# Exp table load in the conditions, row maxima over four fronts, and projections and weight splits spread over two periods

## The chip, the cores and the metric

The kernel runs on one core of one Trainium2 chip. The metric is the device time of one launch in microseconds. Three runs of the kernel before gave 354.13, 354.77 and 354.81 us, median 354.77 us.

## The reference

Input x is (8 batches, 256 tokens, 256 features) in float32. Two layers follow, both conditioned on a vector per batch.

1. An adapter with generated weights: `Wd_b = Wd + 0.1 * (h Wdd^T + bdd)` and the same for `Wu_b`, one pair for each batch; then `x + relu(x Wd_b^T + bd) Wu_b^T + bu`. Generating the weights reads 16 MB of Wdd and Wdu.
2. A transformer block. A condition vector (two SiLU layers) is split in g1, b1, g2, b2, a1, a2. Layer norm, `h = norm(x) * g1 + b1`, q, k, v from one product, attention with 16 heads of 16 over 256 tokens with softmax, output product, `x + o * a1`; then layer norm, `* g2 + b2`, an MLP of width 1024 with tanh-gelu, and `x + y * a2`.

All large products are kept near float32 by splitting each operand in a high and a low part (`_hi`, `_lo`, fp32r) and adding three products: hi*hi, hi*lo, lo*hi. So an operand of such a product costs a rounding copy on ScalarE ("high") and a subtraction on VectorE or GpSimd ("low").

## The kernel before

All engines have their own instruction list, written out by hand; semaphores connect them. Each engine works strictly through its list, so a wait holds everything behind it.

**Conditions.** The generated weights stream through a ring (`delta_chunk`, PE), are copied by ScalarE (`copy_delta`), transposed and added to the base by VectorE. In between stand two SiLU layers. The Exp table of ScalarE is first loaded after the last front.

**Fronts.** Six fronts, b = 0 to 5, make layer norm, h1 and q, k, v of batch b, each working ahead: front b transposes h1 of batch b+1, runs `up(b+2)` and `down(b+3)` of the adapter, and projects q, k, v of batch b (`project_q`, `project_k`, `project_v`, 12 matmuls in two tiles per q, k or v). ScalarE writes the high parts and copies v; VectorE does x1_sum, statistics (`stats1`), `norm1` and the low parts (`q_low`, `k_low`); GpSimd does 1/sqrt, the bias and `h1T_low`. Fronts 3 to 5 also hold the row maxima of batch 0: a `max_pair` on PE (4 matmuls) makes two heads' scores, VectorE's `row_max` (L742) reduces each. There are 3, 3 and 2 pairs in these fronts. After front 5, `negmax_transpose(0)` turns the 16 rows of maxima, ScalarE copies them (`copy_negmax`), and SP's queue writes them into `q_stack` (L261). On that queue `save(5)`, which waits for `k_low(5)` and writes q and k of batch 5 to DRAM, is ahead of it.

**Periods.** Eight periods, i = 0 to 7. In a period PE walks n = 0, 2, ..., 14: a `score_pair` of batch i (q and k stacked so that the negated row maximum is added by the product), from n = 4 on a `max_pair` of batch i+1, at n = 6, 10, 14 the products with v of the set before (`values`); exps go to three PSUM banks in turn, so score pair n waits for exp n-2. Later it issues `o_transpose`, `negmax_transpose(i+1)`, `o_back`, `project_o` and the MLP of batch i-1 (`mlp_in`, `mlp_out`). The rows of q and k of batch i+2 are fetched by SP (`stack`) once period i's scores are done: q rows, then the negmax rows of batch i+1, then k rows. `h2_transpose(i-1)` at n = 2 (n = 4 in period 1) needs the layer norm that follows `project_o(i-1)`; ScalarE's `h2T_high` follows exp 3.

Batches 6 and 7 have no front. Period 0 holds, on PSUM bank ACC, q of 6 (n = 0), k of 6 (n = 4), v of 6 (n = 8), q of 7 (n = 12); k and v of 7 follow in its tail around `o_back(0)`. h1 of batch 7 is transposed behind the fronts and both its copies are made by ScalarE, followed by the high part of wf1 in one copy of 2048 columns and the Exp table. The high part of wf2 is made in period 0 in four quarters, behind exps 3, 7, 11, 15. GpSimd makes the low parts (`weights_low`, L369) of wf1 and wf2 in period 0. The first gelu (period 1) waits for them (`w_lo` 3) as its output tiles lie on the raw weights.

Of the kernel before, what the change touches and what calls it, by code (L numbers as in the profile page):

```python
# [31 lines left out]
FRONTS = 6  # L32

# [28 lines left out]
def build(nc, x_tok, x_feat, cols_in, hbd_in, ident_in, base_in, small_w, wc_in, wqkv_in, wf1_in, wdelta_in,  # L62
          wf2_in, wo_in, rows_in, bcrow_in, out):
    ctx = ExitStack()
    with ctx:
# [164 lines left out]
        def _(sp):  # L230
# [100 lines left out]
            for i in range(B):  # L331
                if i == 1:
                    for p in range(2):
                        sp.wait_ge(qk_saved[p], 16 * (FRONTS // 2))
                if i == FRONTS - 2:
                    sp.wait_ge(qk_late_saved, 16 * 2)
# [10 lines left out]
                if i == 0:  # L347
                    save(B - 2)
                    save(B - 1)
# [6 lines left out]
        def _(pool):  # L356
# [77 lines left out]
            for b in range(FRONTS):  # L434
# [5 lines left out]
                if b == 3:  # L440
                    weights_low(0, wo, wo_f)
            h1T_low(B - 1)

            for i in range(B):
# [12 lines left out]
        def _(act):  # L457
# [80 lines left out]
            def h2T_high(a, banks=H2):  # L538
                act.wait_ge(h2tr_done, a + 1)
                high_of(h2T[0], banks, a, M_G2, M_B2, a + 2).then_inc(h2T_hi, 1)  # L540
# [35 lines left out]
            act.activation(s2[:, :, :], z2[:, :, :], ACT.Silu).then_inc(act_cond, 1)  # L576
            for n in range(3, NCHUNK // 2):
# [13 lines left out]
            for b in range(FRONTS):  # L591
# [4 lines left out]
                if b >= 1:  # L596
                    q_high(b)
                    k_high(b)
# [73 lines left out]
        def _(dve):  # L672
# [60 lines left out]
            def h2T_whole(a, banks=H2):  # L733
# [3 lines left out]
                whole_of(h2T_f, banks, a, M_G2, M_B2, a + 2).then_inc(h2T_f_ready, 1)  # L737
# [92 lines left out]
            k_low(0)  # L830
            for b in range(FRONTS):
                first = 6 * (b - 3)
                if b + 2 < B:
                    x1_sum(b + 2)
                    stats1(b + 2)
                if 3 <= b <= 5:
                    row_max(0, first, M_BANKS[:2])
                    row_max(0, first + 1, M_BANKS[:2])
                if b >= 1:
                    q_low(b)  # L840
                if b + 2 < B:
                    norm1(b + 2)
                if 3 <= b <= 5:
                    row_max(0, first + 2, M_BANKS[:2])
                    row_max(0, first + 3, M_BANKS[:2])
                if b >= 1:
                    k_low(b)
                if b == 0:
# [4 lines left out]
                if 3 <= b <= 4:  # L853
                    row_max(0, first + 4, M_BANKS[:2])
                    row_max(0, first + 5, M_BANKS[:2])

            for i in range(B):
# [5 lines left out]
                for n in range(NH):  # L863
# [4 lines left out]
                    if i == 0 and n == 9:  # L868
                        q_low(B - 1, ACC)
# [41 lines left out]
        def _(pe):  # L911
# [45 lines left out]

            def h1_transpose(b):
                pe.wait_ge(h1_ready, b + 1)
                if b == 0:  # L960
                    transpose_apart((B_H1, M_BANKS[1]), h1[0]).then_inc(h1tr_done, 1)
# [452 lines left out]
```

## Time and profile before

| | |
|---|---|
| median of 3 runs | 354.77 us |
| the profiled execution's own time | 355.27 us |
| span of its trace | 353.5 us |
| mean granted TensorE clock | 0.966 |
| PE busy | 313.0 us (89%) |
| VectorE busy | 206.6 us (58%) |
| ScalarE busy | 209.3 us (59%) |
| GpSimd busy | 105.1 us (30%) |
| DMA queue q1, share of 16 engines | 52.4% |

The span is cut into 40 slices on the page; one is 8.84 us. The fronts run from about 60 to 110 us. Period 0 begins at 115.65 us, period 1 at 146.07 us, period 2 at 177.90 us; periods 2 to 6 take about 26.3 us each. The granted clock is a share of full speed: 1.00 is 2.4 GHz, 0.50 is 1.2 GHz.

### The profile page before, as it was taken

The page shows a single profiled execution, that of the slowest core. Times are in us where ns is not written, and L with a number is a line of the kernel's source. Part 1 is how long each engine was busy: PE and PEld are TensorE (multiplying, and loading weights), DVE is VectorE, ACT ScalarE, POOL GpSimd, SP SyncE. Part 2 cuts the span into 40 slices and gives each one's busy share as a digit, 9 for nine tenths or more (in the row PEclk, how much of TensorE's full clock was granted, in tenths as well). Part 3 has the DMA queues.
Part 4 walks back from the last instruction along what each step waited for, and adds up shares of the span by engine and source line. Part 5 has one row for each costly group of instructions (what it writes and reads, how often), then busy time and mean ns, then how long its engine had stood idle before and what let it go on. Part 6 is the DMA issues. An engine that isn't in the chain of part 4 may idle for free.

```text
span 353.5 us, 6655 instructions
## 1 busy us (share of the span) xinstructions
PE 313.0 (89%) x2624; PEld 241.0 (68%) x2624; DVE 206.6 (58%) x414; ACT 209.3 (59%) x416; POOL 105.1 (30%) x92
## 2 busy tenths in 40 slices
PE   0698687999994898679999999999999999999996
PEld 0223136888883776446976976977977977966896
DVE  0023116766994267556778778778778778731743
ACT  0312014566657574454976976976976976976661
POOL 4000234555533605150044044044044044044130
PEclk9999999999999599958999999999999999999999
DMA  6999999499997005832724715615715711001000
GB/s 256 425 425 420 410 407 419 196 143 285 150 372 307 2 0 92 196 135 52 105 27 109 110 23 117 104 22 118 109 18 124 104 15 59 4 2 60 2 32 30
DMA packets 18079, 52.89 MB, mean 150 GB/s; under 512 B 2928, under 2 KB 5360, under 8 KB 14464
## 3 DMA queue, kind: packets, MB, share of 16 engines
q1 hardware_dynamic: 18048, 52.47, 52.4%
q8 instruction: 21, 0.34, 0.5%
q14 instruction: 10, 0.08, 0.1%
HBM read 41.82 MB, written 10.50 MB: 148 GB/s over the span
## 4 chain that ended last, share of the span: by engine, by line
PE 74%; DMA 9%; ACT 7%; DVE 6%; SPq 2%; issue 2%; POOL 0%; ACTq 0%; DVEq 0%
PE PS L917 35%; PE PS L1067 9%; PE PS L1052 7%; PE PS L1164 5%; PE PS L1033 5%; DMA ring<-wdelta_in 4%; ACT h2T_hi L475 2%; PE PS L941 2%; DMA base<-base_in 2%; PE PS L932 2%; PE PS L948 2%; PE PS L1077 2%; ACT probs L622 2%; DMA k_stack<-qk_scr 2%; PE PS L955 1%
## 5 line engine op out<-in xcount | busy, mean ns | idle before, releaser
L742 DVE TENSOR_REDUCE negmax<-PS 128x2 f32<-128x512 f32 x128 | 82.4, 686 | 18.5 <-PE PS L1033 15.9
L622 ACT ACTIVATE probs<-PS 128x512 f32<-128x512 f32 x128 | 69.4, 596 | 30.7 <-PE PS L1052 29.8
L1052 PE MATMUL PS<-q_stack,k_stack 49*128 49x256 f32 x256 | 34.4, 349 | 11.2 <-DMA q_stack<-negmaxT 5.1
L359 POOL TENSOR_TENSOR rs<-ve,neghalf 128x2 f32<-128x2 f32 x16 | 13.4, 840 | 94.1 <-DVE ve L686 93.4
L917 PE MATMUL PS<-wf_hi,g_hi 128*128 128x256 f32 x128 | 38.8, 303 | 0.0
L1052 PEld LDWEIGHTS PS<-q_stack,k_stack 49*128 49x128 f32 x256 | 20.6, 198 | 26.6 <-ACT probs L622 14.6
L1164 PE MATMUL PS<-ring,hbd 128*32 128x512 f32 x128 | 26.3, 762 | 13.7 <-DMA base<-base_in 10.7
L917 PE MATMUL PS<-h2T_hi,wf_hi 128*128 128x256 f32 x124 | 38.3, 309 | 0.0
L917 PE MATMUL PS<-wf_lo,g_hi 128*128 128x256 f32 x128 | 36.2, 283 | 0.0
L1067 PE MATMUL PS<-probs,v_all 128*32 128x256 f32 x512 | 36.0, 401 | 0.2 <-ACT probs L622 0.2
L917 PE MATMUL PS<-wf_hi,g_lo 128*128 128x256 f32 x128 | 36.1, 282 | 0.0
L917 PE MATMUL PS<-h2T_lo,wf_hi 128*128 128x256 f32 x124 | 35.1, 283 | 0.0
L917 PE MATMUL PS<-h2T_hi,wf_lo 128*128 128x256 f32 x124 | 35.0, 282 | 0.0
L1033 PE MATMUL PS<-k_stack,q_stack 48*128 48x256 f32 x256 | 29.5, 311 | 1.9 <-DVE negmax L742 1.5
L548 ACT ACTIVATE gelu_f<-PS,cols 128x256 f32<-128x256 f32 x64 | 26.4, 464 | 3.2 <-PE PS L1123 3.0
L1033 PEld LDWEIGHTS PS<-k_stack,q_stack 48*128 48x128 f32 x256 | 20.9, 198 | 10.4 <-DVE negmax L742 9.0
L674 DVE TENSOR_TENSOR g_lo<-gelu_f,g_hi 128x512 fp32r<-128x512 f32 x32 | 21.9, 688 | 8.7 <-ACT g_hi L557 8.7
L917 PEld LDWEIGHTS PS<-wf_hi,g_hi 128*128 128x128 f32 x128 | 24.3, 190 | 3.4 <-DVE g_lo L674 0.2
L782 DVE SCALAR_TENSOR_TENSOR w_ad<-PS,base 128x512 f32<-128x512 f32 (+1 forms) x9 | 8.5, 961 | 30.3 <-PE PS L1173 26.8
L917 PEld LDWEIGHTS PS<-h2T_hi,wf_hi 128*128 128x128 f32 x124 | 23.7, 191 | 2.5 <-DVE negmax L742 1.0
L366 POOL TENSOR_TENSOR X<-X,rows 128x512 f32<-128x512 f32 x8 | 10.2, 1272 | 50.7 <-DMA rows<-rows_in 37.7
L917 PEld LDWEIGHTS PS<-wf_lo,g_hi 128*128 128x128 f32 x128 | 24.5, 191 | 0.0
(125 smaller groups left out, 685.9 us busy)
## 6 DMA issues: line engine op xcount, KB each, us to landing
ring<-wdelta_in SPq DMA_DIRECT2D x16, 1024.0 KB, 16.3
qk_scr<-qk_parts SPq DMA_DIRECT2D x7, 1024.0 KB, 8.5
q_stack<-qk_scr SPq DMA_DIRECT2D x48, 128.0 KB, 4.7
k_stack<-qk_scr SPq DMA_DIRECT2D x48, 128.0 KB, 5.3
wf_f<-wf_in SPq DMA_DIRECT2D x2, 1024.0 KB, 12.9
a<-a_scr SPq DMA_DIRECT2D x8, 256.0 KB, 3.3
out<-X SPq DMA_DIRECT2D x7, 256.0 KB, 2.6
wc<-wc_in SPq DMA_DIRECT2D x1, 1024.0 KB
```

The costliest lines, as they stand in the source:

```text
L359: pool.tensor_tensor(rs[:, :], ve[:, :], neghalf[:, :], ALU.pow).then_inc(rs_ready, 1)
L366: pool.tensor_tensor(X[:, b], X[:, b], each_tile(rows[:, 0, :]), ALU.add).then_inc(xb_ready, 1)
L548: last = act.activation(gelu_f[:, f, :], PS[:, f1_bank(c, m), f % 2 * P:(f % 2 + 1) * P], ACT.Gelu_apprx_tanh, bias=column(C_BF1 + f))
L622: act.activation(probs[s % 2][:, j].rearrange("p t q -> p (t q)"), bank(S_BANKS[n % 3]), ACT.Exp, scale=DH ** -0.5).then_inc(exp_done, 1)
L674: return dve.tensor_tensor(lo, x, hi.bitcast(FP32), ALU.subtract)
L742: dve.tensor_reduce(negmax[:, :, r * NE * G + e * G + g], bank2(banks[n % len(banks)]), AX.X, ALU.max, negate=True).then_inc(sm_read, 1)
L782: dve.scalar_tensor_tensor(w_ad[:, :, c0:c0 + nc_].rearrange("p b c -> p c b"), at_.rearrange("p (c b) -> p c b", b=B), DELTA_SCALE, base[ ...
L917: m = pe.matmul(out_, lhs[a], rhs[c], start=first and i == 0 and a == c == 0, stop=last and i == n - 1 and a == 1, **kw)
L1033: m = pe.matmul(PS[:, banks[(n + r) % len(banks)], t * P:(t + 1) * P], q_stack[b % 2][row:row + MROW, e, g, t * 128:(t + 1) * 128], k_stac ...
L1052: m = pe.matmul(PS[:, S_BANKS[(n + r) % 3], t * P:(t + 1) * P], k_stack[i % 2][row:row + MROW + 1, e, g, t * 128:(t + 1) * 128], q_stack[i ...
L1067: m = pe.matmul(PS[32 * j:32 * j + 32, VAL, s % 2 * P:(s % 2 + 1) * P], v_all[:, i, t, c:c + 32], probs[s % 2][:, j, t, :], start=t == 0, ...
L1164: m = pe.matmul(PS[to:to + 32, b2 % 2, :], hbd[:, k, :], data[:, k, j, :], start=k == 0, stop=k == KH - 1)
```

## The change

- **Exp table.** ScalarE loads it with a dummy exp in the conditions, behind the second SiLU; the load behind the fronts is dropped.
- **Row maxima of batch 0.** A table `EARLY_MAX` gives for each front the pair at each of three places: one pair at the end of front 2, three in front 3, three in front 4, one in front 5. `negmax_transpose(0)` stands between `project_q(5)` and `project_k(5)`, `copy_negmax(0)` between `q_high(5)` and `k_high(5)`.
- **Last h1.** `h1_transpose(7)` writes two banks, ScalarE makes the high part and VectorE the whole, at once.
- **Batches 6 and 7.** `project_q(6)` comes before period 0; k of 6 goes in two tiles to n = 2 and 4 of period 0, v of 6 to n = 8 and 12; q of 7 goes to the tail of period 0 (one tile ahead of `negmax_transpose(1)`, one behind `o_back(0)`), k of 7 after it, v of 7 to n = 0 and 2 of period 1. `save(7)` moves behind a wait of SP's period 1.
- **Weight splits.** High part of wf1 in four quarters behind exps 3, 7, 9, 11 of period 0, high part of wf2 behind exps 7, 9, 11, 13 of period 1; the low part of wf2 on GpSimd moves to period 1.
- **Period 1.** `h2T_high(0)` follows exp 5, not 3; the two tiles of `mlp_in(0, 0)` go to n = 8 and 12; they wait for wf1's low part alone, `mlp_out(0, 0)` for wf2's.

```diff
+EARLY_MAX = {2: {2: 0}, 3: {0: 2, 1: 4, 2: 6}, 4: {0: 8, 1: 10, 2: 12}, 5: {0: 14}}
...
                 if i == 1:
                     for p in range(2):
                         sp.wait_ge(qk_saved[p], 16 * (FRONTS // 2))
+                    save(B - 1)
...
                 if i == 0:
                     save(B - 2)
-                    save(B - 1)
...
                 base_of(i)
                 if i == 0:
                     weights_low(1, wf1, wf1_f)
+                if i == 1:
                     weights_low(2, wf2, wf2_f)
                 residual_end(i)
...
             act.activation(s2[:, :, :], z2[:, :, :], ACT.Silu).then_inc(act_cond, 1)
+            act.wait_ge(pool_init, 2)
+            table(ACT.Exp)
...
                     q_high(b)
+                    if b == FRONTS - 1:
+                        copy_negmax(0)
                     k_high(b)
...
-                if b == 5:
-                    copy_negmax(0)
-            h1T_high(B - 1)
-            weights_high(wf1, wf1_f, ld_wf1)
-            act.wait_ge(pool_init, 2)
-            table(ACT.Exp)
+            act.wait_ge(h1tr_done, B)
+            act.wait_ge(v_done, B - 2)
+            high_of(h1T[1][0], (B_H1, B_DN), B - 1, M_G1, M_B1, 2).then_inc(h1T_hi, 1)
+            q_high(B - 2, ACC)
...
-                    if n == 3 and i >= 1:
+                    if i >= 1 and n == (5 if i == 1 else 3):
                         h2T_high(i - 1)
...
-                    if i == 0 and n == 1:
-                        q_high(B - 2, ACC)
-                    if i == 0 and n == 9:
+                    if i == 0 and n == 13:
                         copy_v(B - 2, ACC)
-                    if i == 0 and n == 13:
-                        q_high(B - 1, ACC)
-                    if i == 0 and n % 4 == 3:
-                        weights_high(wf2, wf2_f, ld_wf2, n // 4, 4)
+                    if i == 0 and n in (3, 7, 9, 11):
+                        weights_high(wf1, wf1_f, ld_wf1, (3, 7, 9, 11).index(n), 4)
+                    if i == 1 and n == 3:
+                        copy_v(B - 1, ACC)
+                    if i == 1 and n in (7, 9, 11, 13):
+                        weights_high(wf2, wf2_f, ld_wf2, (n - 7) // 2, 4)
                 copy_o(i, 1)
                 if i == 0:
                     copy_negmax(1)
+                    oT_high(0)
+                    q_high(B - 1, ACC)
                     k_high(B - 1, M_BANKS[1])
-                    oT_high(0)
-                    copy_v(B - 1, M_BANKS[2])
...
+            def early_max(b, place_):
+                if place_ in EARLY_MAX.get(b, ()):
+                    n = EARLY_MAX[b][place_]
+                    row_max(0, n, M_BANKS[:2])
+                    row_max(0, n + 1, M_BANKS[:2])
...
+            dve.wait_ge(h1tr_done, B)
+            dve.wait_ge(h1T_lo, B - 1)
+            whole_of(h1T_f, (B_H1, B_DN), B - 1, M_G1, M_B1, 2).then_inc(h1T_f_ready, 1)
...
                 if i == 0:
                     oT_low(0)
-                    k_low(B - 1, M_BANKS[1])
+                    q_low(B - 1, ACC)
                     residual(0)
                     stats(0, X[:, 0], x2_ready, bn2, bns2_ready, mv2, st2_ready, ve2, ve2_ready)
+                    k_low(B - 1, M_BANKS[1])
...
+                early_max(b, 0)
                 project_q(b)
+                if b == FRONTS - 1:
+                    negmax_transpose(0)
                 project_k(b)
+                early_max(b, 1)
                 project_v(b)
                 if b + 3 < B:
                     down(b + 3)
+                early_max(b, 2)
             h1_transpose(B - 1)
+            pe.wait_ge(x1_ready, B)
+            project_q(B - 2, ACC)
...
-                    if i == 0 and n == 0:
-                        project_q(B - 2, ACC)
-                    if i == 0 and n == 4:
-                        pe.wait_ge(q_lo, B - 1)
-                        project_k(B - 2, ACC)
-                    if i == 0 and n == 8:
-                        pe.wait_ge(k_lo, B - 1)
-                        project_v(B - 2, ACC)
-                    if i == 0 and n == 12:
-                        pe.wait_ge(v_ready, B - 1)
-                        project_q(B - 1, ACC)
+                    if i == 0 and n in (2, 4):
+                        if n == 2:
+                            pe.wait_ge(q_lo, B - 1)
+                        project_k(B - 2, ACC, (n // 4,))
+                    if i == 0 and n in (8, 12):
+                        if n == 8:
+                            pe.wait_ge(k_lo, B - 1)
+                        project_v(B - 2, ACC, (n // 12,))
+                    if i == 1 and n in (0, 2):
+                        if n == 0:
+                            pe.wait_ge(q_lo, B)
+                        project_v(B - 1, ACC, (n // 2,))
...
+                    if i == 1 and n in (8, 12):
+                        if n == 8:
+                            pe.wait_ge(v_ready, B)
+                        mlp_in(a, 0, n // 12)
...
                 if i == 0:
+                    pe.wait_ge(v_ready, B - 1)
+                    project_q(B - 1, ACC, (0,))
                     negmax_transpose(1)
+                    o_back(0)
+                    project_q(B - 1, ACC, (1,))
                     project_k(B - 1, M_BANKS[1])
-                    o_back(0)
-                    project_v(B - 1, M_BANKS[2])
                     project_o(0)
```

## Rows read from the trace of the kernel before

**Rows 1.** The page, 40 slices: granted TensorE clock in tenths.

```profile
PEclk9999999999999599958999999999999999999999
```

**Rows 2.** By stage: us, busy us (x) PE, PEld, DVE, ACT, POOL; clock, DMA, GB/s.

```profile
115.65:139.04 23.39, 21.37 (x184) 16.10 (x184) 12.77 (x22) 14.50 (x31) 8.73 (x3) 0.80 0.13 26
139.04:146.07 7.03, 5.39 (x43) 4.98 (x43) 3.58 (x9) 2.60 (x7) 1.29 (x1) 1.00 0.77 117
146.07:151.25 5.18, 3.38 (x20) 2.11 (x20) 2.49 (x8) 2.17 (x4) 1.97 (x2) 0.76 1.04 300
151.25:168.04 16.79, 14.84 (x130) 9.58 (x131) 10.76 (x18) 9.25 (x17) 3.93 (x4) 0.67 0.27 74
181.13:194.56 13.43, 13.28 (x152) 9.39 (x153) 11.43 (x19) 9.31 (x17) 5.25 (x5) 1.00 0.33 75
```

**Rows 3.** Chain of waits, fronts to period 0: start us, us, what.

```profile
86.39 0.43 PE PS L1033 x4
...
109.64 0.79 DVE qk_parts L697 x2
...
115.65 0.80 PE PS L1052 x4
116.45 2.87 PE PS L917 x12
```

**Rows 4.** Busy time by stage, around the two falls of the clock.

```profile
110.50:114.66 4.16, 0.02 (x1) 0.00 (x0) 0.00 (x0) 4.08 (x6) 2.09 (x3) 1.00 0.66 266
114.66:124.90 10.24, 8.56 (x42) 7.40 (x43) 2.17 (x4) 5.58 (x12) 6.31 (x3) 0.50 0.01 2
...
146.00:148.80 2.80, 1.35 (x12) 0.92 (x12) 1.88 (x7) 2.08 (x4) 0.70 (x1) 1.00 1.07 183
148.80:162.45 13.65, 11.28 (x79) 6.94 (x76) 7.46 (x14) 7.10 (x14) 5.20 (x5) 0.50 0.32 133
```

**Rows 5.** Instructions in order of time, VectorE, 105 to 139 us: start us, us, what.

```profile
105.74 1.28 DVE L742 TENSOR_REDUCE negmax<-PS 128x2 f32<-128x512 f32 x2
...
120.21 0.88 DVE L697 SCALAR_TENSOR_TENSOR qk_late<-PS,cols,qk_late 128x256 fp32r<-128x256 f32 x2 [9.79 <-ACT qk_late L483]
...
125.71 0.88 DVE L697 SCALAR_TENSOR_TENSOR qk_late<-PS,cols,qk_late 128x256 fp32r<-128x256 f32 x2 [2.44 <-ACT qk_late L483]
...
134.23 0.88 DVE L697 SCALAR_TENSOR_TENSOR qk_parts<-PS,cols,qk_parts 128x256 fp32r<-128x256 f32 x2 [1.20 <-ACT qk_parts L483]
135.03 4.01 DVE L742 TENSOR_REDUCE negmax<-PS 128x2 f32<-128x512 f32 x6
```

**Rows 6.** Instructions in order of time, ScalarE.

```profile
29.81 0.60 ACT L565 ACTIVATE dtmp<-PS 128x512 f32<-128x512 f32 x1 [1.82 <-PE PS L1164]
...
106.86 0.84 ACT L483 ACTIVATE qk_parts<-PS,cols 128x256 fp32r<-128x256 f32 x2 [0.60 <-PE PS L917]
...
114.30 1.28 ACT L543 ACT_TABLE_LOAD   x1
...
126.52 0.65 ACT L518 ACTIVATE wf_hi<-wf_f 128x512 fp32r<-128x512 f32 x1
```

**Rows 7.** Chain of waits, period 0 to period 1.

```profile
131.71 1.64 PE PS L917 x12
...
143.66 5.67 DMA k_stack<-qk_scr
...
149.37 0.80 PE PS L1033 x4
```

**Rows 8.** Instructions in order of time, GpSimd: low part of wf2.

```profile
135.77 4.56 POOL L369 TENSOR_TENSOR wf_lo<-wf_f,wf_hi 128x2048 fp32r<-128x2048 f32 x1 [14.66 <-ACT wf_hi L518]
```

**Rows 9.** Instructions in order of time, ScalarE, end of period 2.

```profile
188.36 1.08 ACT L622 ACTIVATE probs<-PS 128x512 f32<-128x512 f32 x2
...
195.27 0.82 ACT L548 ACTIVATE gelu_f<-PS,cols 128x256 f32<-128x256 f32 x2
```

**Rows 10.** Instructions in order of time, PE: first pair of period 2.

```profile
177.90 0.50 PE L1052 MATMUL PS<-q_stack,k_stack 49*128 49x256 f32 x4
```

More of the change, by code:

```diff
@@ L539, in h2T_high @@
                 act.wait_ge(h2tr_done, a + 1)
-                high_of(h2T[0], banks, a, M_G2, M_B2, a + 2).then_inc(h2T_hi, 1)
+                high_of(h2T[0], banks, a, M_G2, M_B2, a + 3).then_inc(h2T_hi, 1)
             def table(func):
@@ L867, in _ @@
                         k_low(B - 2, ACC)
-                    if i == 0 and n == 9:
-                        q_low(B - 1, ACC)
                     if n == 5 and i >= 2:
@@ L956, in transpose_apart, with early_max @@
                 return m
+            def early_max(b, place_):
+                if b == 2 and place_ == 2:
+                    pe.wait_ge(dve_cond, 4)
+                if place_ in EARLY_MAX.get(b, ()):
+                    max_pair(0, EARLY_MAX[b][place_], M_BANKS[:2])
             def h1_transpose(b):
@@ L961, in h1_transpose @@
                     transpose_apart((B_H1, M_BANKS[1]), h1[0]).then_inc(h1tr_done, 1)
+                    return
+                if b == B - 1:
+                    pe.wait_ge(h1T_f_ready, b)
+                    pe.wait_ge(relu_ready, B)
+                    transpose_apart((B_H1, B_DN), h1[1]).then_inc(h1tr_done, 1)
                     return
@@ L969, in project_tile, with project_q @@
                              [(pair(wqkv, full, k, c), pair(h1T[b % 2], full, k, full)) for k in range(KT)])
-            def project_q(b, at_=B_Q):
+            def project_q(b, at_=B_Q, tiles=range(G)):
                 pe.wait_ge(h1T_hi, b + 1)
@@ L976, in project_q @@
                     pe.wait_ge(q_lo, b)
-                project_tile(b, 0, at_, 0)
-                project_tile(b, 0, at_, 1).then_inc(q_done, 1)
+                for g in tiles:
+                    m = project_tile(b, 0, at_, g)
+                if g == G - 1:
+                    m.then_inc(q_done, 1)
             def project_q_first():
@@ L995, in project_q_first, with project_k @@
                 m.then_inc(q_done, 1)
-            def project_k(b, at_=B_K):
+            def project_k(b, at_=B_K, tiles=range(G)):
                 if b == 0:
@@ L1001, in project_k, with project_v @@
                     pe.wait_ge(k_lo, b)
-                project_tile(b, 1, at_, 0)
-                project_tile(b, 1, at_, 1).then_inc(k_done, 1)
-            def project_v(b, at_=B_V):
+                for g in tiles:
+                    m = project_tile(b, 1, at_, g)
+                if g == G - 1:
+                    m.then_inc(k_done, 1)
+            def project_v(b, at_=B_V, tiles=range(TT)):
                 if b == 0:
@@ L1009, in project_v @@
                     pe.wait_ge(v_ready, b)
-                for t in range(TT):
+                for t in tiles:
                     c = slice(t * 128, (t + 1) * 128)
@@ L1014, in project_v @@
                                for k in range(KT)])
-                m.then_inc(v_done, 1)
+                if t == TT - 1:
+                    m.then_inc(v_done, 1)
             def max_pair(b, n, banks=M_BANKS):
@@ L1024, in max_pair @@
                 if n == 2 and b == 1:
+                    pe.wait_ge(h1T_hi, B)
                     pe.wait_ge(h1T_f_ready, B)
+                if n == 0 and b == 2:
+                    pe.wait_ge(k_lo, B)
                 if n == 2 and b >= 2:
@@ L1058, in values @@
                 if t == 0:
+                    if s == 0 and i == 0:
+                        pe.wait_ge(h1T_hi, B)
+                        pe.wait_ge(h1T_f_ready, B)
                     if s == 0 and i >= 1:
@@ L1144, in mlp_out @@
                     pe.wait_ge(g_lo_done, 4 * c + k // 2 + 1)
+                if k == 0 and c == 0:
+                    pe.wait_ge(w_lo, 3)
                 if k == 0 and c >= 1:
@@ L1253, in _ @@
                     down(b + 3)
-                if 3 <= b <= 4:
-                    max_pair(0, first + 4, M_BANKS[:2])
-                if b == 5:
-                    negmax_transpose(0)
+                early_max(b, 2)
             h1_transpose(B - 1)
+            pe.wait_ge(x1_ready, B)
+            project_q(B - 2, ACC)
             pe.wait_ge(q_lo, FRONTS)
```

42 lines of the change are left out of this document (10 added, 32 removed).

## The prediction

> **What bounds the kernel now.** I read the page's table of slices first. The granted clock is full everywhere except in three slices, one behind the fronts and two in the second attention period [rows 1]. Then I cut the span into stages [rows 2]. From period 2's first score pair at 177.90 [rows 10] on, PE is busy nearly all the time (13.28 of 13.43 us in one stretch of period 2, [rows 2]); the order there is not touched, so the change can only move the time at which period 2 starts. All of its effect lies between 84 and 178 us. Before 84 us the chain of waits goes through the stream of generated weights, and nothing on it moves.
>
> In that stretch there are four losses. (a) Period 0's first score pair starts at 115.65, 5.2 us behind the last k_low of batch 5: save of batch 5, the issue of the negmax rows, and their landing [rows 3]. (b) PE has nothing from 110.5 on, and the clock goes from its 2.4 GHz level to 1.2 GHz at 114.66 and stays there until 124.9 [rows 4]. (c) Period 0 carries four projections (36 + 12 matmuls), two of them at the low clock: 12 matmuls take 2.87 us there and 1.64 at the full clock [rows 3, 7]. (d) In 146.0 to 148.8 PE is busy 1.35 of 2.80 us, the clock falls again at 148.8 and stays low for 13.65 us [rows 4].
>
> I write S for a score pair, M for a pair of row maxima, E for the end of period 0's last reduction (139.04, [rows 5]), and take each step in order.
>
> **1. Fronts: the first S, +0.4 us.** One M pair moves into front 2. It costs PE 0.43 us [rows 3] ahead of up(5), which waits for a relu at nearly the same time, so between 0 and 0.43; I take 0.2. Fronts 3 and 4 keep three pairs each, front 5 has one. VectorE has 1.2 us less in front 5, but the transpose of all the row maxima now stands between project_q(5) and project_k(5) on PE's in-order queue, and it waits for the reduction that ends at 105.74 + 1.28 = 107.02 [rows 5], so 107.2 here. The transpose takes 0.3, project_k 1.64 [rows 7], k_high 0.84 [rows 6], k_low 0.8 [rows 3]: 107.2 + 0.3 + 1.64 + 0.84 + 0.8 = 110.8, against 110.43 before. SP's queue still has save(5), which needs k_low(5), ahead of the negmax rows, so the copy of negmax being ready 2 us earlier gains nothing, and S starts at 116.05. Bounds: -0.8, if project_k is not held (then the freed 1.2 us less 0.4 show), and +0.9, if both sides stack. The two-engine h1T(7) and project_q(6) now run at 111 to 114, in the time in which PE waits for those rows anyway: nothing on the path. The Exp load (1.28 us, [rows 6]) at 114.30 ended just ahead of the first S, so removing it alone gains nothing; at its new place ScalarE has 1.82 us free in front of a copy of the weight stream, and the load with its dummy takes 1.5 [rows 6]. If it stuck out, that copy would be late in a stage that waits for chunks by DMA; I bound this at 0.3 us and take nothing.
>
> **2. Period 0 from S to E, 23.39 to 18.8, -4.6 us.** VectorE ends this stage. Before, its run of reductions behind k_low(6) started at 125.71 + 0.88 = 126.59, 10.94 after S [rows 5], because q(6) at 2.87 us was ahead of everything; VectorE had been idle for 9.79 us when q_low(6) began. Now: S pairs 0 and 2 with the first half of project_k(6) reach 3.4 after S, S4, M0 and the second half 5.9, k_high 0.84 and k_low 0.88 give 7.65. That is -3.3. The remaining 14 reductions are 14 x 0.64 = 9.0 us (two in 1.28, [rows 5]); they took 12.45, the difference of 3.5 being q_low(7) with the 1.20 us wait ahead of it [rows 5] and waits for PE. q_low(7) and its wait go (-2.1), the halves of project_v(6) cost no more than the whole did, and I give back 0.75 for a ScalarE that has more in its queue; -1.35. Four quarters of wf1 replace the four of wf2 there, one for one. Bounds for the whole: -2.5, if only the 2.87 us of q(6) count, and -6.1, if the clock rises one step sooner as well.
>
> **3. E to the first M of period 1, 10.33 to 11.0, +0.7 us.** This is the link that readers may miss. M0 of period 1 waits for the k rows of batch 2: transpose of the row maxima just behind E, its copy, two negmax issues, six k_stack issues on SP, the last at 143.66 and 5.67 us until it lands, M0 at 149.37 [rows 7]. The change puts one tile of project_q(7) ahead of that transpose, half of 1.64: +0.7 once the wait for o_aug is counted. The earlier wo product (k_low, v out of the way; S(1,0) comes 6.6 after E, not 7.03) is behind this wait and gains nothing. M0 at 116.05 + 18.8 + 11.0 = 145.85. Bounds: +0.2 (save(7) is issued later and competes less with those rows) and +1.2.
>
> **4. M0 to h2T, 1.88 to 1.2, -0.7 us.** Four matmuls and four transposes at the full clock instead of the low one. Zero if the clock is low.
>
> **5. h2T to o_transpose, 16.79 to 12.2, -4.6 us.** The same stage in period 2 takes 13.43 at the full clock [rows 2], with 12 matmuls of the output MLP more, 1.44 us. That leaves 12.0. h2T_high stands two exps later, so S6 need not wait for it: -0.6. The two halves of mlp_in are the same two. ScalarE gets four quarters of wf2 at 0.52 each (0.65 less the overlap of 0.13 that this row has with the exp at 127.04, [rows 6]) in place of none, 2.1 us, with 9.3 of 13.4 busy in period 2's stage [rows 2]: most fits, I charge 0.8. Bounds: 11.4 and 16.8 (clock low as before).
>
> **6. o_transpose to S(2,0), +0.3 us.** The first gelu waits for the low part of wf2, since its tile lies on the raw weights. GpSimd needs 4.56 us for that [rows 8] and now starts behind the quarter at n = 13. In period 2 the exps of 12 and 13 end at 188.36 + 1.08 = 189.44; with 0.52 and 4.56 that is 194.5, and gelu starts at 195.27 [rows 9]. The margin is 0.75 us; I charge 0.3 since ScalarE is behind by more than one quarter there. project_v(7) in period 1 lies in front of M0, in the wait of step 3.
>
> **Sum.** +0.4 - 4.6 + 0.7 - 0.7 - 4.6 + 0.3 = -8.5. The profiled execution took 355.27 us (span 353.5), so 346.8; the median of the runs shown is 0.50 below it, so 346.3.
>
> **Rule against row.** The clock decides most of steps 4 and 5. The row shows a fall at 148.8 with PE at work for half of the time just before it [rows 4]. The changed order has PE busy some 60% of 142 to 148 (two halves of project_v(7) in it), but one wait of about 1.6 us for M0. The Trainium skill, "TensorE: Matmul & The Clock Gate", Part 1 (The HAM clock gate), tells of the throttle as what follows idleness and of sustained activity as what lifts it; going by idle gaps alone the clock would not fall in period 1, and the time would be 346.3 without a rival. The row makes thin work a cause too, so that rival keeps its chance.
>
> **Rivals.**
> A. The clock falls again in period 1, 0.27. For: the row of 146.0 to 148.8. Against: twelve more matmuls stand there. It takes back step 4 and up to 3.6 of step 5, 4.3 us in all, half of it if PE's denser work behind h2T lifts it at once: 348.5 to 350.6, say 349.8.
> B. The clock never falls before period 0, as project_q(6) shortens the gap of 4.16 us [rows 4], 0.10. PE then has half the durations in the first 6 us, of which about 1.8 shows: 344.5.
> C. The wait for wf2's low part takes the place of what was removed, 0.10. The four quarters push exp 13 later, and each us goes 1:1 into gelu, the next copy of negmax and PE: 2.2 us, so 348.5.
> D. Slower, 0.05. Thinner PE work from 111 us on keeps the clock at 1.2 GHz from period 0 right through period 1. Before, it was low for 10.24 + 13.65 us in two spells [rows 4]. Joined, from 114.7 to 165, it would be low for 26 us more, PE is busy for 85% of such time, and half of that is lost: 11 us, against 8.5 gained: 2.5 above the median of before, 357.3. It decides from some 18 us of added low clock. Against: period 0's end and the tail have PE dense.
> E. The change does not bring what its parts say: M pairs spread and weights spread move nothing since VectorE's total is the same, 0.03: 353.5.
>
> **How the numbers follow.** The forecast has 0.45. Its own range is 344.8 to 348. Over all cases I take 343.7 to 351.2: it leaves out D, E and the tails of A and B. A measurement of this kernel can tell 0.2%, 0.7 us, from no change. Only D and the worst of A with steps 2 and 5 at their bad ends are slower: 0.06. Within 0.2%: 0.04, from E. Faster: 0.90.
>
> **What would show it.** The first S at 116.0, not before 115.6, with the k_low(5) at 110.8 and PE waiting for a reduction between project_q(5) and project_k(5). Last reduction of period 0 at about 134.9. The first M of period 1 behind a landing of k_stack at 145.9, with PE idle 1.5 us. Granted clock full from there. S of period 2 at 169.4. A fall of the clock after 142 would show A; a gelu behind GpSimd's subtraction C. If S(2,0) comes later than 174 the account of steps 2 and 5 is wrong.

## The result, and the profile after

The changed kernel takes 350.84 us in the median of 14 executions (349.35 to 353.45), the kernel before 354.91 us beside it (14 executions, 352.92 to 356.55). The ratio is 0.9889, 95% interval [0.9862, 0.9916]: 3.9 us faster, where 8.5 were forecast. The profiled execution of the changed kernel took 349.59 us (span 347.8), 5.68 less than that of before. In all that follows the medians and ranges count every execution, while the ratios leave out those over 1.5% above the fastest of the same kernel (3 of 12 in again, 2 of 6 in fill0, 1 of 6 in fill01 and in q7late).

The page of the changed kernel, slices of 8.7 us; the rows of PE, VectorE and the granted clock:

```profile
PE   0698777999998599789999999999999999999996
...
DVE  0131214876997186667777777777677777721743
...
PEclk9989999999999699969999999999999999999999
```

There are still two places behind the fronts where the clock is low, as in [rows 1]; they are shorter. A third one lies in the stream of weights (slice 3, where PE waits for chunks); no delay of the fronts from it can be seen: in the run fill1, which has two such spells, the down product ahead of front 2's new pair starts at 83.56 us, and in the kernel before, which has none, at 83.83.

The same stages as in [rows 2], cut at the same events: first score pair, end of period 0 (here and in all stages below the reciprocal, 0.08 us behind the last reduction), first M of period 1, h2T, o_transpose, first pair of period 2. Columns: us, busy us (instructions) of PE, PEld, DVE, ACT, POOL, then granted clock, DMA share, GB/s:

```profile
116.61:135.29 18.68, 17.23 (x162) 12.25 (x163) 11.11 (x18) 12.89 (x26) 5.10 (x2) 0.84 0.18 31
135.29:145.98 10.69, 8.30 (x66) 7.11 (x65) 6.84 (x18) 6.13 (x15) 1.36 (x2) 1.00 0.83 147
145.98:147.42 1.44, 1.44 (x10) 0.98 (x10) 0.00 (x0) 0.36 (x1) 0.61 (x1) 0.72 0.98 415
147.42:161.91 14.49, 13.23 (x130) 8.43 (x131) 10.76 (x18) 10.01 (x19) 7.26 (x5) 0.79 0.36 104
161.91:172.18 10.27, 9.71 (x82) 9.37 (x80) 7.16 (x17) 8.97 (x19) 1.23 (x1) 1.00 0.69 103
```

Period 2 starts at 172.18, against 177.90 [rows 10]: 5.72 us, which is all that the span lost. The granted clock of the fourth stage, 0.79, is the line that matters: at the full clock it would read 1.00. It can be seen us by us; PE alone, 143 to 154 us (columns: us, busy, clock, DMA share, GB/s):

```profile
143.00:144.00 1.00, 1.00 (x10) 1.00 1.12 131
144.00:145.00 1.00, 1.00 (x9) 1.00 1.18 213
145.00:146.00 1.00, 0.04 (x4) 1.00 0.85 360
146.00:147.00 1.00, 1.00 (x8) 0.80 1.01 426
147.00:148.00 1.00, 1.00 (x6) 0.50 0.99 401
...
153.00:154.00 1.00, 1.00 (x8) 0.78 0.00 0
```

The clock goes from 2.4 GHz to 1.2 GHz at 146.6 (0.80 in that us), and comes back at 153.4. PE was busy 2.04 of the 3 us before 146 and again from 145.98 on: one gap, of 0.96 us, and no longer idle stretch.

The chain of waits of the changed kernel, from front 5 on (start us, us, what); it answers to [rows 3] and [rows 7]:

```profile
106.74 1.20 DVE negmax L748 x2
107.94 0.04 issue
107.99 0.39 PE PS L1066 x2
108.37 1.45 PE PS L922 x12
...
109.85 0.85 ACT qk_parts L487 x2
...
112.09 0.32 SPq L248
...
113.27 3.20 DMA q_stack<-negmaxT
...
116.61 0.81 PE PS L1076 x4
...
140.35 5.59 DMA k_stack<-qk_scr
145.94 0.04 issue
145.98 0.50 PE PS L1057 x4
...
158.56 4.59 POOL wf_lo L371
163.17 0.85 ACT gelu_f L552 x2
```

Each link that the prediction named is there: the reduction that holds the transpose (107.99) and so project_k(5), the save (112.09) ahead of the negmax rows, the k rows of batch 2 ahead of M0, GpSimd's subtraction ahead of gelu.

### The profile page after: what moved, and what is told of

Read it like the earlier page. It is cut to its first block, busy times and chain, and to the rows that moved or that the text cites. A ratio compares the mean times of both kernels' runs of the same rounds, so it can differ in the third digit from the quotient of the medians.

```text
span 347.8 us, 6665 instructions
## 1 busy us (share of the span) xinstructions
PE 309.1 (89%) x2624; PEld 237.6 (68%) x2624; DVE 208.2 (60%) x416; ACT 208.5 (60%) x417; POOL 105.1 (30%) x92
## 4 chain that ended last, share of the span: by engine, by line
PE 71%; DMA 9%; ACT 7%; DVE 6%; SPq 2%; issue 2%; POOL 2%; ACTq 0%; DVEq 0%
PE PS L922 33%; PE PS L1094 8%; PE PS L1076 7%; PE PS L1193 5%; PE PS L1057 5%; DMA ring<-wdelta_in 4%; DMA base<-base_in 2%; PE PS L946 2%; PE PS L937 2%; ACT h2T_hi L479 2%; PE PS L953 2%; PE PS L1104 2%; ACT probs L628 2%; DMA k_stack<-qk_scr 2%; DVE negmax L748 1%
## 5 line engine op out<-in xcount | busy, mean ns | idle before, releaser
L1193 PE MATMUL PS<-ring,hbd 128*32 128x512 f32 x128 | 27.2, 698 | 14.1 <-DMA base<-base_in 10.6
L1076 PE MATMUL PS<-q_stack,k_stack 49*128 49x256 f32 x256 | 33.7, 343 | 6.5 <-DMA q_stack<-negmaxT 3.5
L1094 PE MATMUL PS<-probs,v_all 128*32 128x256 f32 x512 | 35.1, 393 | 0.2 <-ACT probs L628 0.2
L1057 PEld LDWEIGHTS PS<-k_stack,q_stack 48*128 48x128 f32 x256 | 20.2, 192 | 11.8 <-DVE negmax L748 10.3
L368 POOL TENSOR_TENSOR X<-X,rows 128x512 f32<-128x512 f32 x8 | 10.2, 1272 | 51.1 <-DMA rows<-rows_in 38.1
L1193 PEld LDWEIGHTS PS<-ring,hbd 128*32 128x32 f32 x128 | 5.7, 119 | 28.3 <-DMA base<-base_in 10.6
```

The lines of the kernel that those rows point to most:

```text
L368: pool.tensor_tensor(X[:, b], X[:, b], each_tile(rows[:, 0, :]), ALU.add).then_inc(xb_ready, 1)
L1057: m = pe.matmul(PS[:, banks[(n + r) % len(banks)], t * P:(t + 1) * P], q_stack[b % 2][row:row + MROW, e, g, t * 128:(t + 1) * 128], k_stac ...
L1076: m = pe.matmul(PS[:, S_BANKS[(n + r) % 3], t * P:(t + 1) * P], k_stack[i % 2][row:row + MROW + 1, e, g, t * 128:(t + 1) * 128], q_stack[i ...
L1094: m = pe.matmul(PS[32 * j:32 * j + 32, VAL, s % 2 * P:(s % 2 + 1) * P], v_all[:, i, t, c:c + 32], probs[s % 2][:, j, t, :], start=t == 0, ...
L1193: m = pe.matmul(PS[to:to + 32, b2 % 2, :], hbd[:, k, :], data[:, k, j, :], start=k == 0, stop=k == KH - 1)
```

## Two theories

**Theory 1, clock.** What is missing is a spell at 1.2 GHz in period 1 that the forecast took to be gone. Where the spells lie varies between executions. The mean granted clock of each execution tells: the share (1 - clock) x 2 of the span is at the low level. In the 14 executions of the changed kernel, 0.980 (13.9 us low) goes with 349.35, 349.50 and 349.74 us, 0.956 (30.9 us low) with 352.41 and 353.45. The mean is a rough guide only: it counts spells in the stream of weights too, and at 0.971 the times go from 349.58 to 352.01 us.

**Theory 2, order.** The missing part is in waits that the new order brings: project_k(5) held, the negmax rows behind the save, gelu behind GpSimd.

To tell them apart, PE was given matmuls whose result nobody reads, in its waits (`filler`), and single places of the order were undone or turned. Each run below was timed beside the kernel before on the same chip; the groups of runs were on three chips, so runs of different groups are compared by their ratios. The filler is:

```diff
+            def filler(n, at_):
+                for _ in range(n):
+                    pe.matmul(PS[:, at_, 0:P], wqkv[0][:, 0, 0:128], wqkv[0][:, 0, 0:P], start=True, stop=True)
```

## Experiments on the clock

**again**: the changed kernel with no edit.

> The changed kernel once more, as the reference of this group. Theory 1 (clock): what is missing from the forecast is the second spell at 1.2 GHz, in period 1; where the spells fall varies from one execution to the next, so the times spread over 4 us and go with the mean granted clock: about 349.5 us at 0.980 to 353 us at 0.956. Theory 2 (order): the missing part is in waits of the new order (project_k of batch 5 held by a reduction, the copy of negmax behind the save of batch 5, gelu behind GpSimd's subtraction); then the time does not go with the clock. Both: 349.3 to 353.5 us.

Median 351.36 us (349.21 to 355.84, 12 executions), ratio 0.9896 [0.9865, 0.9927]. In this profile the second spell was at 150.1 to 156.9, not 146.6 to 153.4: the place is not the kernel's alone. The two shortest executions had a clock of 0.980, the two longest 0.950 and 0.947. Theory 1's picture holds at the ends of the range; the spread was wider than I wrote.

**fill0**: matmuls in the wait for the negmax rows.

```diff
             pe.wait_ge(negmaxT_ready, 1)
+            filler(28, S_BANKS[0])
             for i in range(B):
```

> 28 matmuls of 128x256 whose result nobody reads are put on PE ahead of the first score pair, in the 3.49 us in which PE waits for the negmax rows. Theory 1: the clock stays at 2.4 GHz into period 0, which was low from 116.0 to 122.6; with PE busy for some 5.4 us of that, about 2 us come back, of which 1.5 show, and the spread over executions gets smaller: 1.5 to 2 us under the changed kernel. Theory 2: the clock has no share in it; same time or up to 0.3 us slower for the added matmuls.

Median 350.49 us (346.18 to 354.31, 6 executions), ratio 0.9837 [0.9777, 0.9897]. The intervals overlap, so the total shows nothing; the stages do. Those of fill0, period 0, its tail to M0, and h2T to o_transpose:

```profile
116.63:133.07 16.44, 14.98 (x162) 10.35 (x163) 11.10 (x18) 12.69 (x26) 4.80 (x2) 1.00 0.16 37
133.07:144.04 10.97, 8.29 (x66) 7.10 (x64) 6.83 (x18) 6.42 (x15) 1.65 (x2) 1.00 0.84 148
145.91:162.71 16.80, 15.69 (x130) 10.00 (x131) 10.74 (x18) 10.12 (x19) 7.76 (x5) 0.65 0.26 70
```

Period 0 runs at the full clock and is 2.2 us shorter than the changed kernel's 18.68. Then the clock falls in period 1 at 144.1 and stays low until 157.8, and 16.80 us are as long as before the change [rows 2]. In this execution period 1 gave back what period 0 gained. One profile does not show that the filling caused the longer spell: without it, period 1's spell was 6.8 us long in the changed kernel and 10.2 in q7late.

**fill1**: matmuls in period 1 alone.

```diff
                     project_o(0)
+                    filler(6, S_BANKS[1])
...
                     score_pair(i, n)
+                    if i == 1 and n == 4:
+                        filler(8, M_BANKS[0])
+                    if i == 1 and n == 6:
+                        pe.wait_ge(exp_done, NH + 6)
+                        filler(8, S_BANKS[2])
```

> The changed kernel with the 22 added matmuls in period 1 alone. Theory 1: period 0 as in the changed kernel (18.7 us from first pair to E), h2T to o_transpose 12.6 in place of 14.5, 1.9 to 2.5 us less in all, 348.5 us. Theory 2: 0.5 us more.

Median 348.95 us (348.13 to 349.80, 6 executions), ratio 0.9816 [0.9785, 0.9848]: by the ratios 2.8 us under the run again, the intervals do not overlap, and the spread is 1.7 us. Period 0, and h2T to o_transpose, of fill1:

```profile
116.25:137.62 21.37, 20.24 (x162) 14.13 (x163) 11.11 (x19) 13.01 (x26) 4.79 (x2) 0.68 0.16 27
...
149.54:162.19 12.65, 12.24 (x138) 8.26 (x139) 10.75 (x18) 9.98 (x19) 7.30 (x5) 1.00 0.42 124
```

Period 1's stage is at 12.65 us as expected. Period 0 missed the expectation: 21.37, not 18.7, as its spell was 14 us long in this execution. The same instructions of period 0 have now taken 16.44, 18.68 and 21.37 us with clocks of 1.00, 0.84 and 0.68.

**fill01**: both fillings.

> The 28 matmuls of the other run and 22 more in period 1: 6 ahead of its first score pair, 8 ahead of its first pair of row maxima, 8 ahead of the second. Theory 1: no low clock after the fronts at all; period 1 from h2T to o_transpose falls from 14.5 to about 12.3 us, and the whole is 3.5 to 4.5 us under the changed kernel, 346 to 347 us, with a spread under 1 us. Theory 2: 0.5 us slower for the added matmuls.

Median 346.56 us (345.25 to 350.44, 6 executions), ratio 0.9772 [0.9719, 0.9826]. Stages of fill01:

```profile
116.76:133.19 16.43, 14.97 (x162) 10.34 (x163) 11.10 (x18) 12.69 (x26) 5.07 (x2) 1.00 0.18 36
145.12:157.76 12.64, 12.23 (x138) 8.26 (x139) 10.74 (x18) 9.98 (x19) 7.29 (x5) 1.00 0.34 109
```

The time is the forecast's (346.3), and period 2 starts at 168.01, where the forecast said 169.4. But the condition is not the forecast's: that had 18.8 us for period 0, which took 18.68 with its spell and 16.43 here without. The forecast's condition, a full clock in period 1 alone, is that of fill1, and fill1 stands at 348.95 us. Its period 2 starts at 172.45; with 18.8 us in period 0 in place of its 21.37 it would start at about 169.9 (an estimate: 172.45 less 2.57). So theory 1 holds for what is missing in the profiled execution's period 1. It does not by itself bring the median to the forecast: that took the clock of period 0 as well.

The expected spread under 1 us was wrong. It is 5.2 us at clocks of 0.983 to 0.995, and two executions with 0.990 took 345.25 and 348.47 us. So something besides the mean clock moves single executions, and that stays open.

**bfill**: the kernel before, with fillings in its waits.

```diff
             pe.wait_ge(negmaxT_ready, 1)
+            filler(38, S_BANKS[0])
...
                     pe.wait_ge(v_ready, B)
+                    filler(6, S_BANKS[1])
...
                     score_pair(i, n)
+                    if i == 1 and n < 4:
+                        filler(5, M_BANKS[0])
...
                         h2_transpose(a)
+                        if i == 1:
+                            filler(12, ACC)
```

> The kernel before with added matmuls in its waits: 38 ahead of period 0, 6 ahead of period 1, 5 behind each of its first two score pairs, 12 behind h2_transpose. Theory 1: both spells of low clock go there too; period 0 from first pair to E falls from 23.5 to about 20.3 us, h2T to o_transpose from 16.8 to about 13.2, the whole by 6 to 7 us to about 348 us. That is then the worth of the clock in the kernel before, and the change without the clock is worth only what is between this run and the one with both fillings (346.6 us): some 2 us. Theory 2: 0.5 to 1 us slower than before.

Median 348.05 us (347.23 to 348.78, 5 executions), ratio 0.9794 [0.976, 0.9828]. Stages:

```profile
116.18:136.39 20.21, 17.82 (x185) 12.97 (x186) 12.77 (x22) 14.37 (x31) 8.77 (x3) 1.00 0.22 35
147.51:160.50 12.99, 12.23 (x143) 8.50 (x142) 10.76 (x18) 9.14 (x17) 4.56 (x5) 1.00 0.39 123
```

The clock alone was worth 7.2 us in the kernel before, more than the whole change brought. What the changed order is worth with the clock full is less sure. The totals do not show it: 348.05 and 346.56 are 1.5 us apart in the medians, 0.8 by the ratios, and the intervals overlap (fill01's is [0.9719, 0.9826]). In the profiles period 2 starts 170.37 - 168.01 = 2.4 us earlier. Period 0 gains 3.8 (20.21 to 16.43) and h2T to o_transpose 0.35; its later start takes back 0.6, the tail to M0 0.8 and the first gelu 0.4.

## Experiments on the order

**negback**: the transpose of batch 0's maxima and its copy on ScalarE back behind project_v(5) and copy_v(5).

```diff
                     q_high(b)
-                    if b == FRONTS - 1:
-                        copy_negmax(0)
                     k_high(b)
                 copy_v(b)
+                if b == FRONTS - 1:
+                    copy_negmax(0)
...
                 project_q(b)
-                if b == FRONTS - 1:
-                    negmax_transpose(0)
                 project_k(b)
                 early_max(b, 1)
                 project_v(b)
+                if b == FRONTS - 1:
+                    negmax_transpose(0)
```

> The changed kernel with the transpose of batch 0's row maxima, and its copy, back behind project_v of batch 5; the pairs stay over four fronts. Theory 2 (order): PE's 1.68 us wait for a reduction between project_q and project_k goes, k_low of batch 5 ends some 1.4 us earlier, the negmax rows, behind the save on SP, land as much earlier, the first score pair comes at 115.3 in place of 116.5: 1.2 us less in all. Theory 1 (clock): the start moves likewise, but the total follows the low spells: anything from 1.2 us less to no difference within the spread.

Median 350.13 us (348.53 to 351.84, 6 executions), ratio 0.9856 [0.982, 0.9892]; the interval overlaps that of again. Its period 0:

```profile
115.29:135.43 20.14, 19.02 (x162) 13.38 (x163) 11.11 (x18) 13.01 (x26) 4.61 (x2) 0.75 0.16 29
```

The first pair comes 1.32 us earlier than in the changed kernel, as expected, and period 0 ends at the same time (135.43 and 135.29): the clock was low from 116.3 to 126.5 in place of 115.9 to 122.7. In this execution the longer spell took the earlier start back; the totals show no gain either.

**q7late**: the first tile of project_q(7) behind negmax_transpose(1).

```diff
-                    project_q(B - 1, ACC, (0,))
                     negmax_transpose(1)
+                    project_q(B - 1, ACC, (0,))
                     o_back(0)
```

> The changed kernel with the first tile of project_q(7) behind negmax_transpose(1), not ahead. Step 3 of the prediction: M0 of period 1 hangs on that transpose through the copy, SP's issues and the k rows of batch 2, so it comes 0.7 us earlier after period 0's last reduction (10.0 in place of 10.7), and 0.7 us are gained in all, if h2_transpose is not late (h2 ready at 145.2). Rival: o_back and with it the wo product come no earlier, so nothing changes.

Median 351.10 us (349.30 to 356.00, 6 executions), ratio 0.9884 [0.9835, 0.9933]: no difference from the run again is shown. M0 came 10.32 us behind the end of period 0 in place of 10.69, half of what I had expected, and in this profile the clock then was low from 148.4 to 158.6, so that h2T to o_transpose took 16.91 us. By this one pair of profiles the tile costs 0.4 us.

**swap**: the negmax rows ahead of the save of batch 5 on SP's queue.

```diff
-            save(5)
             stack_negmax(0)
+            save(5)
```

> On SP's queue the two negmax rows of batch 0 go ahead of the save of batch 5. The copy of negmax is ready at 108.8, the save waited for k_low at 111.6. Theory 2: the rows land near 112.5, the first score pair comes at about 113.2 in place of 116.6, right behind project_q(6), and the time falls by 3.4 us. Theory 1: the same 3.4 us, and in addition no gap on PE, so that the clock does not fall ahead of period 0: 4.5 to 5.5 us under the changed kernel, 345.5 to 346.5 us. If neither: the first pair moves, but period 0 waits for VectorE (its reductions start with k_low of batch 6), and less than 2 us are gained.

Median 346.07 us (344.02 to 348.54, 6 executions), ratio 0.975 [0.9702, 0.9798]: by the ratios 5.2 us under the run again. Its period 0, and h2T to o_transpose:

```profile
113.03:129.76 16.73, 14.98 (x163) 10.35 (x163) 11.98 (x20) 13.41 (x28) 8.52 (x5) 1.00 0.31 83
142.13:156.42 14.29, 13.03 (x131) 8.24 (x132) 10.75 (x18) 10.02 (x19) 7.26 (x5) 0.80 0.34 97
```

The first pair starts at 113.03, 3.6 us earlier, right behind project_q(6); PE has no gap, and the clock does not fall ahead of period 0. Period 0 then takes 16.73 in place of 18.68 us, 1.9 more: theory 2's number and theory 1's on top of it. The second spell, in period 1, is still there (0.80). The wait behind the save was in the kernel before and in the forecast too, so this is a gain beyond the forecast and no part of what was missing from it. The profiled execution, 344.02 us, was the shortest of the six.

**bswap**: the same two lines in the kernel before.

> The kernel before, with only the two negmax rows of batch 0 ahead of the save of batch 5 on SP's queue. There the copy of negmax is ready at 110.49 and the save issued at 110.91. If the gain of the swap hangs on the changed order, the first pair comes 0.4 to 0.8 us earlier and the time falls by 0.3 to 0.8 us. If the save itself (1 MB beside the rows) is what makes the rows late, 1.5 us or more.

Median 353.28 us (351.52 to 354.53, 12 executions), ratio 0.995 [0.9924, 0.9977]. The first pair at 113.34, 2.3 us earlier. The rows in its chain of waits:

```profile
111.25 1.96 DMA q_stack<-negmaxT
113.21 0.14 issue
113.34 0.79 PE PS L1052 x4
```

and the row of the kernel before, ahead of the first pair of [rows 3]:

```profile
112.09 3.42 DMA q_stack<-negmaxT
```

They land in 1.96 us; with the save's 1 MB ahead of them it was 3.42. So it is the second expectation: the save slows the rows by its traffic, not only by its place in the queue. But some 2 us is all that the swap brings here (1.8 by the ratio), and 5.2 in the changed kernel. Of the difference, 1.3 us is in the first pair's start (3.6 earlier there, 2.3 here) and 1.9 in the clock of period 0, which still falls here. The early transpose cost the changed kernel a wait on PE; that it pays only when nothing stands ahead of its rows fits these numbers, but no run of the changed kernel has the swap without it.

**swapkf1**: swap, the fillings of period 1, and the k rows of batch 2 ahead of the negmax rows of batch 1.

```diff
+                if i == 0:
+                    stack(i + 2, 1, k_stack)
                 if i + 1 < B:
                     stack_negmax(i + 1)
-                if i + 2 < B:
+                if 0 < i and i + 2 < B:
                     stack(i + 2, 1, k_stack)
```

> Swap on SP's queue, the k rows of batch 2 issued ahead of the negmax rows of batch 1, and the 22 added matmuls in period 1. Theory 1: the clock holds through period 1, h2T to o_transpose takes 12.6 us in place of 14.3, and M0 of period 1 waits no more for rows (8 to 9.4 us after E in place of 10.8): some 3 us under the swap alone, 343 us. If the k rows were not the wait, 1.7 us under the swap.

Median 348.57 us (345.96 to 350.06, 6 executions), ratio 0.9792 [0.975, 0.9835]: worse than swap. I had overlooked that the first pair of period 1 waits for the negmax rows. Its chain of waits:

```profile
134.28 0.66 SPq L263
134.94 0.05 issue
134.98 6.48 DMA q_stack<-negmaxT
141.51 0.50 PE PS L1082 x4
```

8 KB take 6.48 us to land behind the k rows' traffic, and the first pair comes 9.6 us behind the end of period 0 in place of 6.5. That is not the whole difference from swap. In this profile the clock also fell in period 0; PE alone, in columns as above:

```profile
115.00:116.00 1.00, 1.00 (x10) 1.00 0.09 16
116.00:117.00 1.00, 1.00 (x11) 0.62 0.00 0
```

It came back at 124.0, and period 0 took 19.08 us, where swap with the same instructions took 16.73. The start of period 2 is 4.6 us later than in swap: 2.4 from period 0, 4.5 between its end and M0, less 2.1 from M0 on, where the clock came back sooner, and 0.2 of an earlier start. So the swap does not by itself keep the clock up in period 0.

**swapf1**: swap and the fillings of period 1, k rows where they were.

> Swap on SP's queue and the 22 matmuls in period 1, the k rows back behind the negmax rows. The run with the k rows ahead had the negmax rows of batch 1 land 6.48 us after their issue and the first pair of period 1 at 9.6 us behind E in place of 6.5. Expected: 6.5 again, M0 10.8 behind E, h2T to o_transpose 12.6, the whole 343 to 344.5 us.

Median 341.91 us (341.59 to 343.65, 6 executions), ratio 0.963 [0.9595, 0.9665]. Stages:

```profile
113.11:129.84 16.73, 14.97 (x163) 10.35 (x163) 11.98 (x20) 13.42 (x28) 8.49 (x5) 1.00 0.32 83
141.76:154.40 12.64, 12.23 (x138) 8.25 (x139) 10.74 (x18) 9.98 (x19) 7.29 (x5) 1.00 0.42 121
```

No low clock in three of the six executions, 4 to 5 us in the others; all within 2.1 us. It is better than expected (343 to 344.5); a likely reason, not tried alone, is that swap's median, from which I had worked it out, held executions with up to 25 us of low clock.

**swapf1w**: and wf2's quarters behind exps 1, 3, 9, 11.

```diff
-                    if i == 1 and n in (7, 9, 11, 13):
-                        weights_high(wf2, wf2_f, ld_wf2, (n - 7) // 2, 4)
+                    if i == 1 and n in (1, 3, 9, 11):
+                        weights_high(wf2, wf2_f, ld_wf2, (1, 3, 9, 11).index(n), 4)
```

> As the run with the swap and 22 matmuls, and the four quarters of wf2's high part behind exps 1, 3, 9, 11 of period 1, not 7, 9, 11, 13. Step 6 of the prediction: GpSimd's subtraction then ends before gelu's turn, and o_transpose to the first pair of period 2 falls from 10.25 to 9.86 us: 0.4 us less. Rival: the two early quarters make exps 2 to 5 late and cost more than that.

Median 341.45 us (340.97 to 343.52, 6 executions), ratio 0.9618 [0.9584, 0.9652]. GpSimd's subtraction, here and in swapf1:

```profile
149.10 4.57 POOL L371 TENSOR_TENSOR wf_lo<-wf_f,wf_hi 128x2048 fp32r<-128x2048 f32 x1 [2.42 <-ACT wf_hi L522]
...
151.06 4.57 POOL L371 TENSOR_TENSOR wf_lo<-wf_f,wf_hi 128x2048 fp32r<-128x2048 f32 x1 [3.91 <-ACT wf_hi L522]
```

It starts 4.8 us ahead of o_transpose (153.94) here, and 3.3 ahead (154.40) there; o_transpose to the first pair of period 2 fell from 10.27 to 9.88 us, with nothing lost in the stage before (12.65). The two totals do not differ by more than they vary, so the 0.4 us rests on the stages. This is the fastest kernel: 13.8 us under the kernel before, 9.4 under the changed one.

## Why the prediction was wrong, step by step

In the profiled executions the steps came out as follows (us, predicted and measured; period 0 is cut at the reciprocal in both kernels, at 139.12 before and 135.29 after, E of the prediction being the reduction's end 0.08 us earlier):

| step | predicted | measured |
|---|---|---|
| 1 first pair | +0.4 | +0.96 |
| 2 first pair to E | -4.6 | -4.79 |
| 3 E to M0 | +0.7 | +0.44 |
| 4 M0 to h2T | -0.7 | -0.44 |
| 5 h2T to o_transpose | -4.6 | -2.30 |
| 6 to the first pair of period 2 | +0.3 | +0.41 |
| sum | -8.5 | -5.72 |

**The step that failed is 5**, and rival A is what happened. It had a chance of 0.27 and 349.8 us; the profiled execution took 349.59. That these agree so closely is luck: A took back 3.5 us, steps 4 and 5 lost 2.6, and step 1 lost 0.6 more than forecast. The stage of step 5 took 14.49 us with the clock at 0.79. At the full clock it takes 12.64 (fill01, swapf1), where I had 12.2: the working of the stage was right but for 0.4 us, its condition was not. I had this case's own row that the clock falls while PE works half of the time [rows 4], and still gave the clock the benefit since twelve more matmuls stood there. PE was busier than I had put it, 3.04 of the 4 us from 142 to 146, against some 60% for 142 to 148, and the clock fell all the same: at 146.6, with PE busy 2.04 of the 3 us up to 146 and without a break after. The Trainium skill's "TensorE: Matmul & The Clock Gate", Part 1, read as idleness alone as I had set it against the row, would have had the clock full here; the trace of the changed kernel disagrees with that reading, as [rows 4] did. The run fill1 shows what the clock is worth there: with the waits of period 1 filled the stage takes 12.65 us, and the total is 2.8 us under the run again.

**The rest, from 5.7 to 3.9 us, is not in any step.** I took one execution's spells as the kernel's own. They lie differently in each execution, and the changed kernel's profiled one was among its best: 349.59 against a median of 350.84. The three times of before that I had lay within 0.7 us; 14 lay within 3.6. So a term of the sum that comes from the clock is an average over executions. In the profiles of fill0 and negback a gain ahead of a spell was taken back, in that spell or in the next; one profile of each does not show that it must be, but it is a reason not to add steps 2 and 5 as if each kept what it had. I had also said that 0.7 us can be told from no change; the interval of the result is about 1 us to either side.

**Step 1** was right in its mechanism, the reduction that holds project_k(5). 0.43 of the 0.96 was there before front 2's pair (the down product ahead of it starts at 84.26, not 83.83), so the fronts cost 0.53. The reduction that the transpose waits for ended at 107.94, where I had left it at its old 107.02. What I passed over stood in the same step: that the save is ahead of the rows. I used it to explain why nothing was gained, and did not say what it cost: 3.6 us of the first pair's start, and 5.2 in all, by the run swap. The Exp load, for which I took nothing, now runs at 25.13 to 26.41 us, and ScalarE is idle 1.87 us behind it and its dummy: nothing is late there.

**Step 2** came within 0.2 us, in part by luck. Its two terms missed in opposite ways:

```profile
123.94 0.88 DVE L703 SCALAR_TENSOR_TENSOR qk_late<-PS,cols,qk_late 128x256 fp32r<-128x256 f32 x2 [0.99 <-ACT qk_late L487]
...
131.05 4.16 DVE L748 TENSOR_REDUCE negmax<-PS 128x2 f32<-128x512 f32 x6 [0.49 <-PE PS L1057]
```

The run of reductions began at 124.82, 8.2 us behind the first pair, where I had 7.65, and took 10.4 us to 135.21, where I had 12.45 - 1.35 = 11.1. And the clock decides more than either: period 0 took 16.43 to 21.37 us in five profiles with the same instructions in it (changed, again, fill0, fill1, fill01). The order's own share, both kernels at the full clock, is 20.21 - 16.43 = 3.8 us.

**Steps 3, 4 and 6** were within 0.3 us; q7late bears out the mechanism of 3 at about half the size (0.4 of 0.7), and swapf1w that of 6. Rival C is the 0.4 us of step 6 and no more. B did not show in the profile. D's joined spell was not seen either; the longest low time in 26 executions of the changed kernel was 37.5 us, at 355.84 us. That the Exp load and the last h1 on two engines gain nothing was not tried alone.

## What to carry to other kernels

Price the clock apart from the work: cut the stages, put unread matmuls in PE's waits for one run, and see what the order is worth with the clock held; here that set 7.2 us of clock beside some 2.4 us of order, the latter by the stages only. Do not count a low spell as removed because its gap got smaller: the clock fell here behind a gap of 0.96 us too. And do not take the spells of one profile for those of the next execution. And where a chain ends in a small transfer, look at what is ahead of it in its queue and beside it in traffic: two exchanged lines gave more in the changed kernel (5.2 us) than the whole change did (3.9).

## What the runs showed of the hardware

- The clock fell with PE busy 2.04 of 3 us and working when it fell, and place and length of the spells differ between executions of one kernel: in period 1 at 146.6 to 153.4 and at 150.1 to 156.9 for the same instructions.
- Two transfers of 8 KB land in 1.96 us with nothing ahead of them in their queue (bswap), in 3.20 to 3.42 with a 1 MB save ahead of them, and in 6.48 behind twelve row transfers of 128 KB each.
- With fillings in PE's waits the executions of a kernel lay within 1.6 us (bfill), 1.7 (fill1), 2.1 (swapf1) and 2.6 us (swapf1w), but within 5.2 us in fill01, whose clocks were 0.983 to 0.995. Without fillings they lay within 4.1 us (changed kernel) and 6.6 us (the same, again). So low clock is much of the spread, and not all of it.
